# Zero fills of two row tables: from ScalarE's queue in the first stage to 32 pieces on SyncE's queue in the cross attention

## The edit

The two fills leave ScalarE's stream in the latents stage. In the cross attention SyncE issues a 400-row piece of each table for each of the 16 groups (groups 0 and 1 together ahead of the loop, later ones after the second batch of the group). GpSimd waits for 32 pieces, not for two fills.

```diff
@@ latents_phase, scalar
             for w, hi in ((wq, wqh), (wk, wkh)):
                 act.activation(hi[:, :, :], w[:, :, :], ACT.Copy).then_inc(w_hi, 1)
-            if kv["zeros"]:
-
-                act.wait_ge(x_in[C - 1], 16)
-                act.wait_ge(zero_set, 1)
-                for dram in kv["zeros"][:2]:
-                    act.dma_start(dram.rearrange("(p j) d -> p j d", p=P),
-                                  kv["zeros"][2][:, :].unsqueeze(1).to_broadcast([P, SLOTS // P, D])).then_inc(kv["zeros"][3], 16)
             n = 0
@@ xattn_phase, sync
+            def fill_rows(g):
+                n = SLOTS // GRP
+                for dram in kv["zeros"][:2]:
+                    sp.dma_start(dram[bass.ds(g * n, n), :].rearrange("(p j) d -> p j d", j=4),
+                                 kv["zeros"][2][0:n // 4, :].unsqueeze(1).to_broadcast([n // 4, 4, D])).then_inc(kv["zeros"][3], 16)
+
...
             load(1, 3)
             load_tail(1, 1)
+            if kv["zeros"]:
+                fill_rows(0)
+                fill_rows(1)
             with sp.Fori(2, GRP) as g:
                 for j in range(4):
                     load(g, j)
                     load_tail(g - (j < 2), (j + 2) % 4)
+                    if j == 1 and kv["zeros"]:
+                        fill_rows(g)
@@ experts_phase, gpsimd
-            pool.wait_ge(keep["zeroed"], 32)
+            pool.wait_ge(keep["zeroed"], 32 * GRP)
```

## What the kernel has to compute

```python
def reference(x, ctx_1024, ...):
    x = x + _L0_xattn_ref(ctx_1024, _layernorm(x, axis=-1), ...)
    x = x + _L0_attn_ref(_layernorm(x, axis=-1), ...)
    x = x + _L0_ffn_ref(_layernorm(x, axis=-1), ...)
    return x

def _L0_xattn_ref(x, latents, gamma_x, beta_x, gamma_l, beta_l, Wq, Wkv, Wo):
    ...
    xn = layer_norm(x, gamma_x, beta_x)
    ln = layer_norm(latents, gamma_l, beta_l)
    q = (ln @ Wq).reshape(b, m, h, d)
    kv_x = xn @ Wkv
    ...
    kv_l = ln @ Wkv
    ...
    k = jnp.concatenate([k_x, k_l], axis=2)
    v = jnp.concatenate([v_x, v_l], axis=2)
    sim = jnp.einsum('bhid,bhjd->bhij', q, k)
    attn = jax.nn.softmax(sim, axis=-1)
    out = jnp.einsum('bhij,bhjd->bhid', attn, v)
    ...

def _token_moe(h, gate_W, gate_b, exp_W1, exp_b1, exp_W2, exp_b2):
    ...
    top_v, top_i = jax.lax.top_k(logits, TOP_K)
    ...
    for e in range(NUM_EXPERTS):
        mid = jax.nn.gelu(flat @ exp_W1[e] + exp_b1[e], approximate=False)
        y_e = mid @ exp_W2[e] + exp_b2[e]
        out = out + w_full[:, e:e + 1] * y_e
```

## Where the time went without the edit

| what | before |
|---|---|
| median of 3 runs (lowest to highest) | 1741.76 us (1737.05 to 1742.68) |
| the profiled execution's own time | 1736.85 us |
| its span | 1735.0 us |
| mean granted TensorE clock | 0.866 |
| TensorE matmul, weight load busy | 1374.4 us (79%), 1198.7 us (69%) |
| VectorE, ScalarE, GpSimd busy | 1203.1, 777.9, 702.7 us |
| bytes moved | 82.71 MB |

### One profiled run, no edit

How to read it: one execution, slowest core, us unless ns; L and a number is a source line. 1 busy time by engine, 2 the same in 40 slices (tenths; PEclk the granted TensorE clock), 3 DMA queues, 4 the chain that set the end, 5 groups by cost and what they waited for, 6 DMA issues and landing times. The chain is left out here.

```text
span 1735.0 us, 29759 instructions
## 1 busy us (share of the span) xinstructions
PE 1374.4 (79%) x9318; PEld 1198.7 (69%) x9319; DVE 1203.1 (69%) x2892; ACT 777.9 (45%) x2062; POOL 702.7 (40%) x589
## 2 busy tenths in 40 slices
PE   2869999999999999985777868989901879877770
PEld 1657888888888888864566657888801869877770
DVE  5459999999999999944544348787640755676643
ACT  1336656666656665642654523333311346443340
POOL 2134444444444444422334444444348440343306
PEclk9989999999999999996888977676655889978895
DMA  9411001100010011001000000000034321121014
GB/s 325 147 35 36 28 27 29 32 27 27 27 34 27 27 30 31 23 24 55 1 1 1 1 1 1 1 0 0 1 134 153 104 79 36 61 97 36 25 42 140
DMA packets 52246, 82.71 MB, mean 48 GB/s; under 512 B 7328, under 2 KB 36960, under 8 KB 50144
## 3 DMA queue, kind: packets, MB, share of 16 engines
q1 hardware_dynamic: 32176, 41.34, 8.0%
q0 software_dynamic: 5376, 25.17, 4.2%
q10 hardware_dynamic: 14640, 15.53, 2.6%
HBM read 54.43 MB, written 27.59 MB: 47 GB/s over the span
## 5 line engine op out<-in xcount | busy, mean ns | idle before, releaser
L370 POOL TENSOR_TENSOR a_K<-a_r 128x512 f32<-128x512 f32 x128 | 174.6, 1364 | 239.8 <-DVE a_r L446 239.8
L27 PE MATMUL a_psK<-a_xh,wkh 128*128 128x256 f32 x512 | 159.0, 311 | 1.4 <-DVE a_xl L427 1.4
L1991 DVE CAST e_dh<-e_mid 128x256 fp32r<-128x256 f32 x168 | 82.9, 493 | 109.8 <-ACT e_mid L1946 109.8
L27 PE MATMUL e_ps<-e_xh,e_w1h 128*128 128x256 f32 x336 | 101.6, 302 | 65.9 <-ACT e_mid L1946 60.8
L29 PE MATMUL a_psK<-a_xh,wkl 128*128 128x256 f32 x512 | 145.9, 285 | 0.0
L28 PE MATMUL a_psK<-a_xl,wkh 128*128 128x256 f32 x512 | 145.6, 284 | 0.0
L633 PE MATMUL a_psS<-a_K,a_Q 128*128 128x289 f32 x512 | 138.2, 411 | 1.9 <-POOL a_K L370 1.9
L1946 ACT ACTIVATE e_mid<-e_ps,e_be 128x256 f32<-128x256 f32 x168 | 78.1, 475 | 109.0 <-DVE e_dl L1993 98.6
L412 DVE SCALAR_TENSOR_TENSOR a_cen<-a_C,a_mv,gb 128x256 f32<-128x256 f32 x128 | 119.5, 975 | 0.0
L1993 DVE TENSOR_TENSOR e_dl<-e_mid,e_dh 128x256 fp32r<-128x256 f32 x168 | 113.1, 673 | 5.7
L27 PEld LDWEIGHTS e_ps<-e_xh,e_w1h 128*128 128x128 f32 x336 | 66.6, 198 | 71.9 <-ACT e_mid L1946 64.2
(11 more groups left out here) (293 smaller groups left out, 4322.9 us busy)
## 6 DMA issues: line engine op xcount, KB each, us to landing
a_C<-in_ctx SPq DMA_DIRECT2D x64, 256.0 KB, 2.7
e_w<-in_e_w POOLq DMA_DIRECT2D x16, 1024.0 KB, 5.2
token_rows<-zero ACTq DMA_DIRECT2D x1, 6400.0 KB, 25.4
expert_rows<-zero ACTq DMA_DIRECT2D x1, 6400.0 KB, 45.0
expert_rows<-e_yr SPq DMA_DIRECT2D x23, 256.0 KB, 2.2
e_xs<-token_rows SPq DMA_DIRECT2D x22, 256.0 KB, 2.7
a_xt<-tail_values SPq DMA_DIRECT2D x64, 33.0 KB
X<-in_x SPq DMA_DIRECT2D x4, 512.0 KB, 7.7
```

The costliest lines, as they stand in the source:

```text
L27: eng.matmul(out, a[0], b[0], start=start, stop=False)
L370: pool.tensor_tensor(K[j % 2][:, 2 * G:2 * G + 2, 0:256], r1[G][:, :, :], r2[G][:, :, :], ALU.add).then_inc(s["keys"], 1)
L1991: dve.tensor_copy(dh[:, f, :], mid[f % 2][:, :]).then_inc(s["hi"], 1)
```

## Timing with the edit

Change in run time: -0.64%.

| what | before | after |
|---|---|---|
| median of 10 runs (lowest to highest) | 1738.49 us (1732.87 to 1742.86) | 1728.38 us (1721.0 to 1732.53) |
| ratio, 95% interval | | 0.9936 (0.9916 to 0.9956) |
| the profiled execution's own time, its span | 1736.85 us, 1735.0 us | 1727.45 us, 1725.7 us |
| mean granted TensorE clock | 0.866 | 0.866 |

The ratio says 1738.49 x 0.0064 = 11.1 us saved, between 7.6 and 14.6 us. Busy times are as before: TensorE 1375.3 us, VectorE 1203.2 us, ScalarE 777.9 us. What changed is when work starts.

What follows compares the result with a forecast made beforehand. The first stage's chain was taken as held by ScalarE's blocked stream, TensorE pacing the cross attention. 1741.8 - 11.3 us, pieces at nothing, gave 1730.5, lowered to 1729.5 us; 8 times in 10 between 1722 and 1737 us.

Steps and rivals of the forecast that it cites:

- The copy can start near 22.8 us: First stage: ScalarE's first copy of a transposed block, without the fill issues ahead, starts 11.3 us earlier than 34.1 us.
- All that follows in the stage moves along: First stage: everything after ScalarE's first copy moves earlier with it, by the same 11.3 us.
- SyncE's 64 stores do not become the limit: First stage: SyncE waited 19.1 us for normalised rows and ended 11.6 us before TensorE; both move together.
- The 32 pieces in the cross attention cost nothing: Cross attention: 32 issues of 400 KB fit SyncE's 543.0 us of waiting; TensorE, busy 622 of 640 us, sets the pace.
- 1.2 us a piece: Cross attention: issue time of one 400 KB piece, scaled from the 19.74 us fill; 2.5 us a group.
- The sum, 1730.5 us: Whole kernel: 1741.8 - 11.3 us, lowered to 1729.5 us because the three runs before reach down to 1737.
- The strongest way to end slower: Cross attention: pieces delay context loads, 2.5 us exposed 16 times, about 1770 us; slower by over 0.3% given 0.03.

## Review

### Why the prediction was right

**Main cause.** Before the change ScalarE's instruction stream issued two zero fills of 6.55 MB one behind the other. The first issue took 0.65 us; the second took 19.74 us, from 14.33 to 34.07 us. ScalarE's first copy of a transposed chunk stood behind it, and that copy was the next step of the chain that sets the first stage: TensorE had finished the transposes at 22.70 us and VectorE and TensorE waited. With the fills gone from that stream the copy starts at 22.72 us, where it was 34.11 us, the next stage's first load is issued at 89.26 us where it was 100.98 us, and the kernel takes 1728.38 us where it took 1738.49 (ratio 0.9936, 0.9916 to 0.9956). What held the second issue is not shown by any run; it returned at 34.07 us, before the first fill had landed (near 13.65 + 25.4 = 39.05 us).

This is shown, not only argued. Keeping the fills out of the stage but making ScalarE busy for 18.45 us at the same point brought the time back to that of before (1737.93 us, ratio 0.9994, 0.9975 to 1.0013). Leaving the first fill in the stage and moving only the second kept all of the gain (1727.02 us, ratio 0.9932).

Point by point:

- *The copy can start near 22.8 us, which is 11.3 us earlier.* Right: 22.72 us, 11.39 us earlier. The stage became 11.72 us shorter; the 0.33 us beyond that go with the granted clock. From the first copy to the next stage's first load it took 66.5 us at a clock of 0.98 after and 66.9 us at 0.97 before; it took 66.6 us at 0.98 with one whole fill left in the stage, 66.2 us at 0.98 with ScalarE held by copies, and 67.4 us at 0.96 with the pieces doubled.
- *All that follows in the stage moves along, and SyncE's 64 stores do not become the limit.* Right: SyncE ended its part 11.6 us before TensorE in both kernels. It was right for this placement only. With the fills cut into 16 pieces and spread over ScalarE's copies in the same stage, the stores' issues took 1292 ns in the median, not 422, the last store landed after TensorE and VectorE were done, and the kernel took 1742.64 us.
- *The 32 pieces in the cross attention cost nothing, since SyncE waits there and TensorE sets the pace.* Right: that stage took 619.61 us to its last context load, 619.55 before, and 619.58 with twice the pieces. The estimate of 1.2 us a piece, in proportion to the fill that blocked, was on the high side: in the trace after, 30 of the 32 pieces took 0.82 to 0.96 us to issue, and the last two of the four that stand in a row 2.05 and 1.59 us.
- *The sum, 1730.5 us, lowered to 1729.5 us.* Measured 1728.38 us; by the ratio 11.1 us were saved, where 11.3 were forecast. That the time itself came out within 1.1 us is in part luck. The sum started from 1741.8 us, the median of three runs, and ten runs gave 1738.49 us. In the profiled pair the first stage gave 11.72 us, the last 20 us of the cross attention took 3.86 us back, and the later stages gave 1.5 us; of these only the first had been forecast.
- *The strongest way to end slower: pieces ahead of the context loads make these late, 1770 us.* It did not happen. The median load lands in 2.6 us, 2.7 before, and VectorE and TensorE waited for no transfer in that stage after its start, not with the doubled pieces either.

The rival cause, that 13.1 MB less in the first stage is what helps, is worth at most 0.95 us of the 11.72, by one trace of each: with ScalarE held and no fill in the stage the next stage's first load was still at 100.03 us.

What stays open: in the two profiled executions 3.86 us of the gain are lost in the last 20 us of the cross attention, where the clock was 0.71 after and 0.91 before. In the six traces (before, after and four variants of the fills) that stretch took 18.59 to 24.12 us at clocks of 1.00 to 0.71, the shortest with the most fill bytes and long ones also where no fill was in the stage, so the fills do not order it; why the clock was lower in some executions is not shown.

The Trainium skill's page "Perfetto Trace Analysis", section "DMA Instruction — HWDGE (DVE, Sync)", says that the recorded window of an issue covers the wait for the descriptor generator and its use, and that a transfer may start before generation ends where more descriptors are made than its buffer holds. The trace has only the whole window, 0.65 us and 19.74 us for two issues of the same shape; which part of it was waiting no run here shows. The Trainium skill's page "DMA: Bandwidth & Descriptors", section "Issuing engines are not separate DMA queues", calls the time to initiate a DMA usually small beside the DMA itself. Here it was 19.74 us of 45.0 us to landing, so for this issue the measurement decides: its time was not small.

### What to carry to other kernels

A DMA issue is an instruction in its engine's stream: look up its own duration in the timeline, not only its time to landing, and see what stands behind it. Where an engine is on the chain, give large transfers to one that mostly waits, in a stage where it has waiting time, or keep so few in the queue that the issue returns at once (one whole fill cost 0.65 us here, the second 19.74). Before cutting a transfer into pieces inside the busy stage, check the slack of the other queues as well: pieces there took the whole gain away.

### What the runs showed of the hardware that was not expected

- A fill in flight from ScalarE's queue lengthens SyncE's issues, also while ScalarE issues nothing. SyncE's issue of a 32 KB store took 421 ns in the median and at most 442 with no fill in the stage. In the kernel before, ScalarE's last issue ended at 34.07 us, and the stores issued from 43.5 to 49.8 us still took 1163 to 1276 ns; from 61.6 us, with the fills landed, they took 421 to 422 ns. With 16 pieces of 800 KB spread over the stage it was 1292 ns in the median and 2420 at most. Which part of the path the two queues share here is not shown.
- The issue of a fill of 6400 rows of 1 KB returned after 0.65 us where no fill stood ahead of it, in two kernels, but the issue of that shape right behind it held the stream for 19.74 us.
